# Attention on eight Trainium2 cores: row maxima taken two groups of heads ahead of the scores instead of three

### What is the reference?

```python
q = _rope((x @ Wq) ...); k = _rope((x @ Wk) ...); v = (x @ Wv) ...    # 32, 8, 8 heads of 16
scores = jnp.einsum('bhgqd,bhkd->bhgqk', qg, k) / jnp.sqrt(jnp.float32(dk))
mask = jnp.triu(jnp.full((S, S), jnp.finfo(jnp.float32).min, dtype=jnp.float32), 1)
attn = jax.nn.softmax(scores + mask, axis=-1)
out = jnp.einsum('bhgqk,bhkd->bhgqd', attn, v)
h = h + out @ Wo
h = h + ffn(layernorm(h))      # two layers, 512 -> 2048 -> 512
```

### What does the change do?

`AHEAD` in the attention becomes 2. Every engine's loop starts at -2, so two groups of maxima precede the first scores, and groups 2 to 7 of the maxima stand between the scores of groups 0 to 5. Group 0 is turned in the last iteration before the scores, group `g + 1` in the iteration of the scores of `g`. Nothing else is altered; the number of instructions is the same.

```diff
@@ attention
-        uses, tiles, AHEAD = [], [], 3
+        uses, tiles, AHEAD = [], [], 2
         for g in range(-AHEAD, KV):
             m = g + AHEAD
             for unit in range(UNITS):
```

### What does the profiler show before the change?

The page is one execution under the profiler, slowest core; times in us unless marked ns, Lnnn a source line. Parts: engine busy times, 40 slices in busy tenths (PEclk is TensorE's granted clock), DMA queues, the critical chain, the costliest instruction groups (busy, mean ns, idle before and its releaser), DMA issues. The chain is left out here.

```text
span 180.3 us, 3291 instructions; the slowest of 8 cores (173.5 to 180.3 us)
## 1 busy us (share of the span) xinstructions
PE 127.7 (71%) x1180; PEld 76.1 (42%) x1180; DVE 120.9 (67%) x272; ACT 118.0 (65%) x261; POOL 45.5 (25%) x141
## 2 busy tenths in 40 slices
PE   0000000099856999539899998989998999999991
PEld 0000000099854567524455553434343354445570
DVE  2999999991175475418995597682528859988411
ACT  4999995394042869529664798666972847995430
POOL 1000000000005000001155154252300657997700
PEclk9999999999999988865888888888888888888888
DMA  5999992000009994739133333149600000000102
GB/s 101 258 327 316 229 218 64 0 4 4 4 10 249 290 333 161 158 79 217 12 119 121 116 123 117 21 140 324 160 4 0 0 0 0 0 2 0 62 0 87
DMA packets 7743, 19.97 MB, mean 111 GB/s; under 512 B 880, under 2 KB 3888, under 8 KB 7248
## 3 DMA queue, kind: packets, MB, share of 16 engines
q1 hardware_dynamic: 6576, 15.58, 32.5%
q10 hardware_dynamic: 1152, 4.19, 7.5%
HBM read 18.25 MB, written 1.47 MB: 109 GB/s over the span
## 5 line engine op out<-in xcount | busy, mean ns | idle before, releaser
L490 PE MATMUL psK<-ssm_phases,ssm_v 128*32 128x32 f32 x384 | 11.8, 283 | 36.5 <-ACT ssm_phases L277 36.5
L991 DVE TENSOR_REDUCE mx<-psP 128x2 f32<-128x512 f32 (+2 forms) x40 | 23.1, 604 | 13.4 <-PE psP L818 8.2
L490 PEld LDWEIGHTS psK<-ssm_phases,ssm_v 128*32 128x32 f32 x384 | 11.7, 195 | 36.5 <-issue 36.5
L958 ACT ACTIVATE prob<-psS 128x512 f32<-128x512 f32 x32 | 18.7, 604 | 9.3 <-PE psS L845 9.0
L1109 ACT ACTIVATE w_signs<-w_stage 128x1024 bf16<-128x1024 f32 x16 | 16.9, 1054 | 7.5 <-PEq L561 4.3
L1068 POOL TENSOR_SCALAR_AFFINE_SELECT prob<-prob 128x256 f32<-128x256 f32 x32 | 12.9, 407 | 19.8 <-ACT prob L958 19.1
L1115 ACT ACTIVATE w_stage<-w_stage 128x1024 f32<-128x1024 f32 x16 | 16.9, 1059 | 0.3
L716 PE MATMUL psP<-sb_wo,att 128*128 128x512 f32 (+1 forms) x32 | 14.1, 712 | 0.0
L635 POOL MEMSET ln_power<- 128x3 f32 x1 | 0.1, 100 | 51.7 <-POOLq L146 51.7
L277 ACT ACTIVATE ssm_phases<-ssm_w,consts 128x960 f32<-128x960 f32 (+2 forms) x8 | 7.3, 1000 | 5.2 <-DVE ssm_w L467 5.2
L869 PE MATMUL psW<-prob,heads_v 128*32 128x192 f32 (+1 forms) x128 | 10.1, 441 | 0.8 <-POOL prob L1068 0.8
(11 more groups left out here) (211 smaller groups left out, 321.9 us busy)
## 6 DMA issues: line engine op xcount, KB each, us to landing
w_stage<-in_w SPq DMA_DIRECT2D x8, 512.0 KB, 9.6
w_stage<-in_w ACTq DMA_DIRECT2D x8, 512.0 KB, 3.8
heads_q<-in_padding SPq DMA_DIRECT2D x1, 1920.0 KB, 21.8
sb_wq<-in_wq SPq DMA_DIRECT2D x1, 1024.0 KB, 9.1
sb_wo<-in_wo SPq DMA_DIRECT2D x1, 1024.0 KB, 15.0
b_rows<-in_b SPq DMA_DIRECT2D x1, 1024.0 KB, 6.6
rope<-in_rope SPq DMA_DIRECT2D x1, 640.0 KB, 6.6
q_rows<-rope_parts SPq DMA_DIRECT2D x4, 160.0 KB, 3.6
```

The lines of the kernel that those rows point to most:

```text
L490: mm = nc.tensor.matmul(psK[b][j * STEP:(j + 1) * STEP, row - r0], V[:, part, :, h], apart[:, part, :, :, h], start=(part == 0), stop=(par ...
L958: nc.scalar.activation(prob[:, (g // 2) % 2, i % (2 * GQ), :], o[:, :], ACT.Exp, scale=DK ** -0.5).then_inc(s_exp, 1)
L991: done(nc.vector.tensor_reduce(to, of, AX.X, ALU.max, negate=True), n)
```

### What were the times without the change?

| | before |
|---|---|
| time, median of 3 runs | 182.31 us (182.27 to 182.73) |
| profiled execution: time, span of its slowest core | 181.75 us, 180.3 us |
| TensorE busy | 127.7 us (71%) |
| VectorE busy | 120.9 us (67%) |
| ScalarE busy | 118.0 us (65%) |
| GpSimd busy | 45.5 us (25%) |
| maxima by VectorE (L991), 40 | 23.1 us |
| exponentials of heads by ScalarE (L958), 32 | 18.7 us |
| stage of attention: run-up of maxima alone | 79.4 to 89.5 us |
| stage of attention: groups with scores | 89.5 to 131.5 us |

### What was expected?

The prediction took TensorE, busiest and in fixed order in the attention stage, as the bound: 10.7 (waits) - 3.2 (run-up) + 2.5 (maxima) - 3 (absorbed waits) = 7 us slower, so 189.3 us, range 185.5 to 194.0.

### What happened to the run time?

Slower: a run takes 7.4% more time than it did.

The kernel after takes 194.11 us (median of 6 runs, 193.35 to 195.54) against 182.20 us before (6 runs, 181.54 to 182.73). The ratio is 1.0742, 95% interval 1.0646 to 1.0839: slower by 7.4%. The profiled execution took 194.0 us, with a span of 192.6 us on its slowest core, core 5. Core 5 here and core 7 in the profile before had the same granted clock outside of its drops, 0.81 in this stage, so these two can be compared row by row.

The account below looks back on a forecast made before the run.

Parts of the forecast that it names:

- its sum, 10.7 us: TensorE's waits for the stores of row maxima before the scores, all groups: 2.1 + 5.1 + 3.5 = 10.7 us.
- one estimate, 3.3 us from a store's issue to its landing: Path of the row maxima to the heads' buffer: two issues of 0.74 us and a transfer, 3.3 us; at most 4.5 us.
- 2.1, 1.7 and 3.5 were expected: Waits before scores: group 0 about 2.1 us, groups 1, 3 and 5 each about 1.7 us, group 7 about 3.5 us.
- about 3 us of waits for the other engines (exponentials, the causal mask) that the new pauses absorb: TensorE's attention stage: waits for other engines vanish into the new pauses, taking about 3 us off the sum.
- the clock was named as a risk: TensorE's clock can drop in pauses, as after the idle time before this stage (0.50); widens only the upper side.
- 3.2 us less run-up: Before the first scores: one group of maxima fewer, so scores start at 86.74 instead of 89.98, 3.2 us earlier.
- 2.5 us of maxima back in: Sixth group: the maxima dropped from the run-up move here and lengthen TensorE's path by about 2.5 us of products.
- The rival: Small stores land within 2 us, most waits under 1 us hide in existing pauses: 181.0 us; chance of faster 0.05.

### Why was the prediction wrong in size?

The forecast was slower, by 7 us to 189.3 us, with 194.0 us as the upper bound. The kernel became slower by 11.9 us, to 194.11 us. The way and the main mechanism were foreseen; two terms of the sum were wrong.

**Main cause: the scores wait for the stores of their maxima.** The row maxima of a group of four heads travel through VectorE's copy, two stores of SyncE's queue and back into the queries' buffer; before, they had a lead of more than a whole group, and no score waited. With the lead cut to the rest of one group, five of the eight groups wait, 10.2 us together. Taking that wait away with the order of the change kept (the stores still ran, into a buffer that nobody reads) gave 182.09 us, ratio 0.999 to the kernel before; cutting the lead alone, in the old order, gave 195.18 us, ratio 1.0735. The forecast named this path and these groups, and its sum, 10.7 us, was close to the 10.2 us measured.

**Its parts were off in both directions.** It took one estimate, 3.3 us from a store's issue to its landing, with two issues of 0.74 us in it; after the first group an issue took 0.61 to 0.65 us. Where no load held the stores up by more than some tenths, the first store's issue to the scores' start was 2.35 to 2.57 us, which makes the waits of groups 0, 1 and 7 1.3, 0.9 and 2.5 us where 2.1, 1.7 and 3.5 were expected. With a 512 KB weight load of ScalarE issued while one of the stores was being issued, it was 4.2 to 4.6 us (groups 5 and 3: 117.76 to 121.92 and 101.28 to 105.88), and the waits were 2.6 and 3.0 us where 1.7 were expected. Moving those two loads cut these waits to 0.59 and 0.61 us and gave 189.76 us, ratio 1.0438. That the sum came out near was luck: two errors cancelled. The Trainium skill, page DMA: Bandwidth & Descriptors, section Issuing engines are not separate DMA queues, says that transfers started by different engines run on the same 16 DMA engines and interleave. The trace agrees that they share: the load held the 16 engines at 94% from 104 to 105 us. It does not show them interleave in group 3: the small store on the other queue got its ten packets only when the load was all but through.

**Failed step: "about 3 us of waits for the other engines (exponentials, the causal mask) that the new pauses absorb".** The pauses absorbed next to nothing. TensorE was busy for 40.1 of the 42.05 us of the stage with scores before the change, which bounds its idle time there at under 2 us, so the profile before already forbade the 3 us. Two waits went, 0.78 us for GpSimd's split of the maxima and 0.25 us for an exponential, and one for GpSimd's causal mask came in group 6, 0.93 us. Not even these are the work of the pauses: in the kernel whose scores do not wait for the stores the first two are missing as well, and the new one stands there with 1.11 us. They belong to the new order of the maxima. The wait of 0.77 us for the mask in group 4 stood in every trace, before and after. The term was 0 to 0.2 us where the forecast had 3.

**Failed step: the clock was named as a risk but not put in the sum.** Behind the three longer waits (2.3 to 2.8 us idle) the granted clock was 0.50 to 0.55, the level of 1.2 GHz, for 3 to 4 us of full work, against 0.81 elsewhere. With TensorE kept busy in those waits, the same stretches took 1.10, 1.22 and 1.31 us less: 3.6 us that belonged in the sum. The median span of cores at a mean clock under 0.90 went from 191.4 to 188.8 us, with 0.6 us lost again to a fall of the clock in group 0. The Trainium skill, page TensorE: Matmul & The Clock Gate, section HAM oscillation — how this bites in real kernels, describes a kernel whose waits for DMA throttle the engine, so that the next tile of work starts cold. The trace agrees, with 0.50 from 105.9 to 109.0 us behind the wait of group 3.

**The run-up and the moved maxima.** The forecast had 3.2 us less run-up and 2.5 us of maxima back in. The scores could have begun 7.41 us after the stage's start instead of 10.58, 3.2 us less, as forecast. The moved maxima cost 2.0 us of products, and the wait of 0.78 us went with them: 1.2 us net. Two smaller items cancel, the turning that moved to group 6 (0.3 us) and the wait of 0.25 us for an exponential that went. With the new wait for the mask, the shorter run-up leaves a gain of about 1 us by this sum. With the scores' wait taken out, the stage took 49.4 us to the last head's scores with two groups ahead and 50.0 us with three, and the kernels 182.09 and 181.94 us, the same within their intervals: most of what leaves the run-up comes back later.

**The sum as it should have been:** 10.2 (waits for the stores) + 3.6 (clock) - 3.2 (run-up) + 1.2 (maxima back in) + 0.9 (new wait for the mask) = 12.7 us. The table of starts of the two slowest cores gives 12.7 us for the stage, the runs 11.9 us for the kernel.

**The rival** in the forecast was that the small stores land within 2 us and hide in pauses that exist. They took 2.35 us at best, and there were hardly any pauses.

Not settled: why the second store's packets went behind the whole load, although the two were issued from different engines and the store's issue had ended (102.57) before the load's packets began (after 103.1). In both cases the load's issue had ended just before that of the first store that was held up: 102.48 and 102.57 us in group 3, 118.27 and 118.37 us in group 5. With the two loads moved, some of the second store's packets did pass among those of the load, but the last only at its end. That it happens, and that it costs some 2 us, is measured. Where in the path the store stands is not. Open too is what makes the clock fall, since waits of about one length were and were not followed by it (below).

### What carries over to other kernels?

A software pipeline's lead must cover the round trip of what it hides, and be counted at its shortest point: here issue, landing and semaphore took 2.4 to 2.6 us alone and up to 4.6 us beside a large load, and the distance left between two groups was 1.6 us. What a wait costs on TensorE is the wait and the clock behind it, a third on top here (3.6 on 10.2 us), so put both in the sum. Before writing that a wait will be absorbed, subtract busy from span for the stage: the idle time there is all that can be absorbed.

### What did the hardware show that was not expected?

A store of 1 KB on SyncE's queue, issued from 101.93 to 102.57 us while a load of 512 KB was issued on ScalarE's (102.14 to 102.48), had its packets 2.7 us after its issue ended instead of 0.5 us.

And short waits can be followed by work at the lower clock. The wait of 2.31 us before group 7 (133.3 to 135.6 us, clock 0.81 in it) was followed by 0.55, while waits of 1.11 and 0.69 us were not followed by a fall in that execution. A wait of 1.24 us before group 0 was followed by 0.50 in the kernel with only the lead shortened, and by 0.81 in the kernel with two loads moved; there a wait of 1.00 us before group 6 was followed by 0.50. So the length of a wait alone does not tell whether the clock falls.
